# Softmax attention scored two tiles ahead, and linear attention with head pairs in one tile, in a six-stage transformer kernel

### Which function is being tuned?

```python
Q = (nx @ Wq.T).reshape(B, S, H, dk).transpose(0, 2, 1, 3)
Kc = nx @ Wkc.T
Vc = nx @ Wvc.T
scores = jnp.einsum('bhsd,btd->bhst', Q, Kc) * scale
attn = jax.nn.softmax(scores, axis=-1)
out = jnp.einsum('bhst,btd->bhsd', attn, Vc)
```

```python
q = l2norm(jax.nn.silu(short_conv(hidden_states @ Wq.T, conv_q)).reshape(b, l, h, dk))
k = l2norm(jax.nn.silu(short_conv(hidden_states @ Wk.T, conv_k)).reshape(b, l, h, dk))
v = jax.nn.silu(short_conv(hidden_states @ Wv.T, conv_v)).reshape(b, l, h, dk)
...
inter = jnp.einsum('bqhk,bhkv->bqhv', q_c, W)
qk = jnp.einsum('bqhd,bkhd->bhqk', q_c, k_c) * mask
intra = jnp.einsum('bhqk,bkhv->bqhv', qk, v_c)
W_new = W + jnp.einsum('bchk,bchv->bhkv', k_c, v_c)
...
gate = hidden_states @ Wg.T
return o * gate @ Wo.T
```

### Which lines change?

In the softmax attention the scores of two tiles are issued ahead instead of one, with three buffers f_S; VectorE takes the reciprocal of tile t before the mask of tile t+2.

In the linear attention:
- Two heads share a 32-row group of partitions. The queries are laid out twice per group (even head kept, odd head kept) with `t_par`, and the scores are 8 products of 32 contraction rows and 256 columns. The values are weighed by 8 products with 32 output rows and 256 columns, plus 2 for the start state; the result holds each channel under both heads' weights. ScalarE (`odd`) and VectorE (`pick`) take the right one, and TensorE turns it to tokens (`by_token`).
- VectorE masks in 2 instructions a tile instead of 4.
- The sums of squares are 8 products of 512 columns instead of 32 of 8 columns, with a square root over channels-on-partitions and 8 transpositions.
- The gate's 4 projection groups move behind the others, two of them into the loop.
- For three of the six convolutions ScalarE makes the first tap while it evicts, with the factor 1 + weight that GpSimd prepares.

```diff
-        f_S = [view(12 * K + 512 * j, 4, P) for j in range(2)]
+        f_S = [view(o, 4, P) for o in (12 * K, 12 * K + 512, 14 * K + 512)]
...
             sc(0)
+            sc(1)
             for t in range(TT):
-                if t + 1 < TT:
-                    sc(t + 1)
+                if t + 2 < TT:
+                    sc(t + 2)
                 turn(t)
                 if t:
...
             def soft(t):
-                st = f_st[t % 2]
+                st = f_st[t % 3]
                 dve.wait_ge(*S.at("f_s", t + 1))
-                if t >= 2:
-                    dve.wait_ge(*S.at("f_pt", t - 1))
-                nc.vector.tensor_tensor(f_S[t % 2].rearrange("p (o c) k -> p o c k", o=2),
+                if t >= 3:
+                    dve.wait_ge(*S.at("f_pt", t - 2))
+                nc.vector.tensor_tensor(f_S[t % 3].rearrange("p (o c) k -> p o c k", o=2),
                                         ps[:, 2 * (t % 2):2 * (t % 2) + 2, 0:2 * P].rearrange("p o (c k) -> p o c k", c=2),
                                         f_neg.unsqueeze(1).unsqueeze(1).broadcast_to([P, 2, 2, P]), ALU.add).then_inc(S["f_sm"], 1)
                 dve.wait_ge(*S.at("f_sm", t + 1))
-                ch.link(nc.vector.tensor_reduce(st[:, 2, :], f_S[t % 2], AX.X, ALU.max))
+                ch.link(nc.vector.tensor_reduce(st[:, 2, :], f_S[t % 3], AX.X, ALU.max))
                 nc.vector.tensor_scalar(st[:, 0, :], st[:, 2, :], -1.0, None, ALU.mult).then_inc(S["f_max"], 1)
             soft(0)
+            soft(1)
             for t in range(TT):
-                if t + 1 < TT:
-                    soft(t + 1)
                 dve.wait_ge(*S.at("f_exp", 4 * t + 4))
-                nc.vector.reciprocal(f_st[t % 2][:, 2, :], f_st[t % 2][:, 1, :]).then_inc(S["f_rec"], 1)
+                nc.vector.reciprocal(f_st[t % 3][:, 2, :], f_st[t % 3][:, 1, :]).then_inc(S["f_rec"], 1)
+                if t + 2 < TT:
+                    soft(t + 2)
                 if t >= 1:
                     heads_out(dve, t - 1)
...
-        t_qm = [view(26 * K + 2048 * j, DC, HPC, P) for j in range(2)]
-        t_S = [view(30 * K + 2048 * j, XH, P) for j in range(2)]
+        t_qm = [view(26 * K + 2048 * j, DC, 2, P) for j in range(2)]
+        t_odd = [view(26 * K + 512 + 2048 * j, DC, P) for j in range(2)]
+        t_oc = [view(26 * K + 768 + 2048 * j, DC, P) for j in range(2)]
+        t_S = [view(30 * K + 2048 * j, 4, DC, 2 * P) for j in range(2)]
...
-                                for n in range(4) for m in range(DC) for h in range(NH)], "a" * 16, list(range(8)))
-            pe.wait_ge(*S.at("tp_ev_a", 16))
+                                for n in range(3) for m in range(DC) for h in range(NH)], "a" * 12, list(range(8)))
+            pe.wait_ge(*S.at("t_hm", 2))
             for n in range(4):
                 pe.wait_ge(*S.at("t_sq", n + 1))
-                for t in range(TT):
-                    o = (n // 2) * P + t * XH + (n % 2) * HPC
-                    mm = nc.tensor.matmul(ps[:, 4, o:o + HPC], t_sq[n // 2][:, n % 2, t * P:(t + 1) * P], hmask,
+                for h in range(NH):
+                    mm = nc.tensor.matmul(ps[32 * n:32 * n + 32, 4 + h, :], t_hmask, half(t_sq[n // 2], n % 2, h),
                                           start=True, stop=True)
             mm.then_inc(S["t_ss"], 1)
+            pe.wait_ge(*S.at("tp_ev_a", 12))
             pe.wait_ge(*S.at("t_root", 1))
+            for t in range(TT):
+                mm = nc.tensor.transpose(ps[:, 6 + t // 4, (t % 4) * P:(t % 4 + 1) * P], t_sd2[:, t * P:(t + 1) * P], ident)
+            mm.then_inc(S["t_rT"], 1)
+            def gate(g):
+                m, h = g // 2, g % 2
+                if g >= 2:
+                    pe.wait_ge(*S.at("tp_ev_a", 12 + g - 1))
+                for k in range(DC):
+                    mm = nc.tensor.matmul(ps[:, (2 if g < 2 else 6) + h, :], t_w[3][:, k, m * P:(m + 1) * P], half(U[1], k, h),
+                                          start=(k == 0), stop=(k == DC - 1))
+                mm.then_inc(S["tp_mm"], 1)
+            gate(0)
+            gate(1)
             pe.wait_ge(*S.at("t_silu", 6))
+            pe.wait_ge(*S.at("tp_ev_a", 14))
             for t in range(TT):
                 for c in range(DC):
                     o = (t % 2) * D + c * P
-                    mm = nc.tensor.transpose(ps[:, 4 + (t // 2 + 1) % 4, o:o + P], t_x[2][:, c, t * P:(t + 1) * P], ident)
+                    mm = nc.tensor.transpose(ps[:, t // 2, o:o + P], t_x[2][:, c, t * P:(t + 1) * P], ident)
                 if t % 2:
                     mm.then_inc(S["t_vT"], 1)
-            pe.wait_ge(*S.at("t_rn", 1))
             for g in range(8):
-                n, c, h = g // 4, (g // 2) % 2, g % 2
+                h, n, c = g // 4, (g // 2) % 2, g % 2
+                pe.wait_ge(*S.at("t_rn", n + 1))
                 if g >= 4:
                     pe.wait_ge(*S.at("t_qk", g - 3))
                 for t in range(4 * h, 4 * h + 4):
-                    mm = nc.tensor.transpose(ps[:, g % 4, (t % 4) * P:(t % 4 + 1) * P],
+                    mm = nc.tensor.transpose(ps[:, 4 + g % 4, (t % 4) * P:(t % 4 + 1) * P],
                                              t_rep[:, n, t, c * P:(c + 1) * P], ident)
                 mm.then_inc(S["t_nrm"], 1)
             pe.wait_ge(*S.at("t_vev", 4))
+            pe.wait_ge(*S.at("t_qk", 4))
+            def sc(t):
+                pe.wait_ge(*S.at("t_qm", t + 1))
+                for c in range(DC):
+                    for r in range(4):
+                        if t and c == 0 and r % 2 == 0:
+                            pe.wait_ge(*S.at("t_mask", 2 * (t - 1) + r // 2 + 1))
+                        rows = slice(32 * r, 32 * r + 32)
+                        mm = nc.tensor.matmul(ps[:, r, c * D:(c + 1) * D], t_x[1][rows, c, t * P:(t + 1) * P],
+                                              t_qm[t % 2][rows, c].rearrange("p i q -> p (i q)"), start=True, stop=True)
+                        if c == DC - 1:
+                            mm.then_inc(S["t_s"], 1)
+            def weigh(t):
+                if t >= 2:
+                    pe.wait_ge(*S.at("t_oev", t - 1))
+                pe.wait_ge(*S.at("t_mask", 2 * t + 2))
+                for c in range(DC):
+                    cols = slice(c * D, (c + 1) * D)
+                    nc.tensor.matmul(ps[:, 4 + t % 2, cols], t_W0[:, c, :],
+                                     t_x[0][:, c, t * P:(t + 1) * P].unsqueeze(1).broadcast_to([P, 2, P]),
+                                     start=True, stop=False, skip_group_check=True)
+                    for r in range(4):
+                        o = c * P + 32 * r
+                        mm = nc.tensor.matmul(ps[32 * r:32 * r + 32, 4 + t % 2, cols], t_v[:, t, o:o + 32],
+                                              t_S[t % 2][:, r, c, :], start=False, stop=True, skip_group_check=True)
+                mm.then_inc(S["t_om"], 1)
+            def by_token(t):
+                pe.wait_ge(*S.at("t_pick", t + 1))
+                for c in range(DC):
+                    mm = nc.tensor.transpose(ps[:, 4 + t % 2, c * P:(c + 1) * P], t_oc[t % 2][:, c, :], ident)
+                mm.then_inc(S["t_tok"], 1)
+            sc(0)
             pe.wait_ge(*S.at("t_qk", 8))
...
             for t in range(TT):
                 if t + 1 < TT:
                     sc(t + 1)
...
+                if 1 <= t < 3:
+                    gate(t + 1)
+                weigh(t)
+                if t:
+                    by_token(t - 1)
+            by_token(TT - 1)
...
...
+            def copies(lo, hi):
+                for g in range(lo, hi):
+                    n, m, h = g // 4, (g // 2) % 2, g % 2
+                    act.wait_ge(*S.at("tp_mm", g + 1))
+                    dst = (t_raw + [t_g])[n]
+                    if 6 <= g < 12:
+                        act.wait_ge(*S.at("t_hm", 3))
+                        nc.scalar.activation(half(t_x[n], m, h), ps[:, g % 8, :], ACT.Copy, scale=t_tap[:, 2 * n + m:2 * n + m + 1])
+                    bank = g % 8 if n < 3 else (2 if g < 14 else 6) + h
+                    nc.scalar.copy(half(dst, m, h), ps[:, bank, :]).then_inc(S["tp_ev_a"], 1)
             def silu(n):
                 act.wait_ge(*S.at("t_conv", n + 1))
                 x = t_x[n // 2][:, n % 2, :]
                 nc.scalar.activation(x, x, ACT.Silu).then_inc(S["t_silu"], 1)
-            for n in range(4):
-                silu(n)
+            def square(n):
                 act.wait_ge(*S.at("t_silu", n + 1))
                 nc.scalar.activation(t_sq[n // 2][:, n % 2, :], t_x[n // 2][:, n % 2, :],
                                      ACT.Square).then_inc(S["t_sq"], 1)
+            copies(0, 6)
+            silu(0)
+            square(0)
+            copies(6, 8)
+            silu(1)
+            square(1)
+            copies(8, 10)
+            for n in (2, 3):
+                silu(n)
+                square(n)
+            copies(10, 12)
```

(107 more changed lines are left out.)

### What did one profiled run look like?

One profiled execution on the slowest core, in us unless ns is written; L12 is line 12 of the kernel. 1 busy time (PEld: TensorE's weight loads), 2 busy tenths in 40 slices (PEclk: granted clock), 3 DMA queues, 4 the chain that ended last, 5 costly groups with the idle time before them and its releaser, 6 DMA issues.

```text
span 1894.6 us, 24102 instructions
## 1 busy us (share of the span) xinstructions
PE 1665.3 (88%) x8807; PEld 801.0 (42%) x8824; DVE 1054.9 (56%) x1548; ACT 752.7 (40%) x1191; POOL 750.1 (40%) x484
## 2 busy tenths in 40 slices
PE   7999987968999999999988669999705979899998
PEld 4777754422222222222235344444402467544443
DVE  2444452558999999999972333222377553522121
ACT  1444422466766767767751221111414231121121
POOL 0444432078998999989972010000000032000000
PEclk8999986979999999999987669999856879699999
DMA  2111101012000001000004100110180100100110
GB/s 69 39 34 39 39 12 53 0 58 67 8 13 19 20 14 30 7 19 25 13 7 175 67 0 17 34 35 32 34 182 10 33 1 1 45 23 22 45 44 22
DMA packets 37896, 66.64 MB, mean 35 GB/s; under 512 B 13765, under 2 KB 24409, under 8 KB 36261
## 3 DMA queue, kind: packets, MB, share of 16 engines
q1 hardware_dynamic: 34612, 64.47, 11.6%
q10 hardware_dynamic: 3200, 1.07, 0.2%
HBM read 56.33 MB, written 9.20 MB: 35 GB/s over the span
## 4 chain that ended last, share of the span: by engine, by line
PE 53%; POOL 22%; issue 11%; DVE 9%; DMA 2%; ACT 1%; SPq 1%; DVEq 0%; POOLq 0%; ACTq 0%
POOL arena L1258 20%; PE ps L1478 6%; PE ps L2214 6%; PE ps L2225 6%; PE ps L201 4%; PE ps L1491 3%; PE ps L350 3%; PE ps L341 3%; PE ps L224 3%; PE ps L363 2%; PE ps L1989 2%; PE ps L376 2%; PE ps L2005 2%; PE ps L217 1%; PE ps L387 1%
## 5 line engine op out<-in xcount | busy, mean ns | idle before, releaser
L1258 POOL TENSOR_TENSOR arena<-arena 128x768 f32<-128x768 f32 x248 | 532.6, 2189 | 19.3 <-DVE arena L1175 19.3
L878 PE MATMUL ps<-arena 32*128 32x512 f32 x1520 | 315.5, 649 | 0.7 <-ACT arena L1063 0.7
L1178 DVE TENSOR_TENSOR arena<-arena,ps 128x1024 f32<-128x1024 f32 x248 | 301.8, 1217 | 10.8 <-POOL arena L1258 4.4
L2171 POOL TENSOR_TENSOR arena<-arena 128x1024 f32<-128x1024 f32 x16 | 29.9, 1897 | 431.5 <-DVE arena L2104 418.3
L1056 ACT ACTIVATE arena<-arena 128x1024 f32<-128x1024 f32 x124 | 131.1, 1057 | 135.3 <-DVE arena L1158 135.3
L1158 DVE TENSOR_TENSOR arena<-arena,ps 128x1024 f32<-128x1024 f32 x124 | 151.4, 1221 | 21.1 <-PE ps L889 8.4
L926 PE MATMUL ps<-arena 128*32 128x512 f32 (+15 forms) x1024 | 137.1, 608 | 9.4 <-DVE arena L1178 9.0
L1063 ACT ACTIVATE arena<-ps 128x1024 f32<-128x1024 f32 x124 | 127.1, 1025 | 22.1 <-PE ps L878 7.4
L1478 PE MATMUL ps<-arena 128*128 128x512 f32 x288 | 131.9, 602 | 1.0 <-ACT arena L1543 0.6
L1065 ACT ACTIVATE arena<-arena 128x1024 f32<-128x1024 f32 x124 | 131.1, 1057 | 3.9
L878 PEld LDWEIGHTS ps<-arena 32*128 32x128 f32 x1520 | 103.0, 185 | 66.5 <-issue 58.8
(11 more groups left out here) (307 smaller groups left out, 2388.4 us busy)
## 6 DMA issues: line engine op xcount, KB each, us to landing
arena<-ctxT SPq DMA_DIRECT2D x32, 257.0 KB, 3.0
arena<-ctxT SPq DMA_DIRECT2D x8, 1028.0 KB, 15.5
arena<-L_ffn_w SPq DMA_DIRECT2D x16, 512.0 KB, 4.3
arena<-ctx_rows SPq DMA_DIRECT2D x8, 960.0 KB
arena<-L_ffn_eW SPq DMA_DIRECT2D x8, 512.0 KB, 3.7
m_rows<-arena SPq DMA_DIRECT2D x12, 256.0 KB, 2.8
arena<-m_rows SPq DMA_DIRECT2D x32, 64.0 KB
m_yd<-arena SPq DMA_DIRECT2D x64, 32.0 KB, 2.3
```

The lines of the kernel that those rows point to most:

```text
L878: mm = nc.tensor.matmul(ps[:, bank + jj, :], weights[r], m_row[r, n // CH % 2, n % CH, :], start=start, stop=True)
L1178: nc.vector.tensor_tensor(m_h[:, u, n % 2], m_xa[:, u, n % 2], ps[:, bank:bank + 2, :], ALU.add).then_inc(S["m_use"], 1)
L1258: nc.gpsimd.tensor_tensor(x, x, m_h[:, u, (n - 1) % 2].rearrange("p j d -> p (j d)")[:, own], ALU.mult).then_inc(S["m_kept"], 1)
```

### What were the times without the change?

| what | us |
|---|---|
| median of 3 runs | 1894.87 |
| lowest and highest of them | 1893.93, 1897.09 |
| time of the profiled execution | 1896.26 |
| span in the profile | 1894.6 |
| softmax attention loop, by the chain of waits | 1061.5 to 1115.8 |
| linear attention, projection, by the chain of waits | 1488.7 to 1518.7 |
| linear attention, loop over tiles, by the chain of waits | 1549.2 to 1615.3 |
| linear attention, end of its last product | 1631.8 |

### Faster or slower?

New time over old: 0.9744, so faster.

| what | us |
|---|---|
| before, median of 4 runs | 1895.98 (1893.93 to 1897.67) |
| after, median of 4 runs | 1848.04 (1844.4 to 1848.79) |
| ratio | 0.9744, 95% interval 0.9727 to 0.9761 |
| span in the profile, before and after | 1894.6, 1846.2 |

What follows compares the result with a forecast made beforehand. The prediction took TensorE and the dependence between engines to bound both changed stretches. From 1894.9 us it took 12 off for softmax attention and 36 for linear attention, giving 1847 us, range 1830 to 1864.

Steps and rivals of the forecast that it cites:

- Softmax loop, 12 us forecast: Softmax attention loop: a tile falls from 6.9 to about 5.1 us, over 7 intervals 12 us off.
- the 6.9 us of a middle tile: Softmax loop before: one tile, 1077.96 to 1084.86, including scores 1.18 and mask and maximum 1.6 us.
- With scores two ahead, mask and maximum leave the chain: Softmax loop: scores, mask and maximum leave the chain of waits; what remains is about 5.1 us a tile.
- Ahead of the linear loop, 16 us forecast: Before the linear loop: sums of squares hide behind the convolutions, norms are done about 1533 instead of 1549, 16 us off.
- Linear loop, 26 us forecast: Linear attention's loop: VectorE sets the pace, about 40 us against 66, so 26 us off.
- TensorE at 3.0 us a tile and VectorE at 3.7: Linear loop: TensorE needs 3.0 us a tile; VectorE, with two masks, a wait and the pick, 3.7 and sets the pace.
- a falling clock stretching it to 4.3: Linear loop: TensorE idles and its clock falls a little, so a tile is taken as 4.3 us rather than 3.7.
- the two gate groups: Gate projection groups moved into the linear loop, expected to add 2 us to it.
- the weighing, forecast 1.7: Linear loop, TensorE's weighing of the values: expected to fall to 1.7 us a tile at full clock.
- 1520 records of 32-row products in 315.5 us: Linear attention: 32-row products run nearly four abreast, 1520 of 649 ns filling 315.5 us, 0.21 each.
- Tail, +6 forecast: After the linear loop: some 6 us longer, since variance, pick and scaling of the first half no longer hide.
- 36 for 32.7: Linear attention altogether: 16 us ahead of the loop plus 26 in it, less 6 in the tail, 36 us off.

### Why was the prediction right in its sum, and where its steps were off?

The forecast was 1847 us, and 1848.0 was measured. Main cause: two loops shortened by about the same amount, the linear attention's by narrow products in place of 512-column ones and one product per head (66.1 to 41.2 us, of which the tail behind it took 7.1 back), and the softmax attention's by a shorter chain per tile (54.3 to 37.3 us). The work ahead of the linear loop gave a third part (60.5 to 45.6 us). Putting only the softmax part into the kernel before gave 1878.7 us (-17.9), the reshaped linear loop beside it 1860.1 (-18.6), the work ahead of that loop and the gate's move 1848.0 (-12.1).

**Softmax loop, 12 us forecast, 17.0 measured.** The forecast kept normalisation, transposition, values, head copies and reciprocal in the chain, 5.1 us a tile, with TensorE's durations of the kernel before (1.12 and 1.71 us). Those belonged to a mean granted clock of 0.59. In the new loop TensorE's granted clock is 1.00 in the steady part, the transposition takes 0.67 us, and the values finish beside ScalarE's eviction and exponentials. What sets a tile is 0.58 of eviction, 1.17 of exponentials, 0.19, 1.05 and 0.67: 3.8 us with the hand-overs. Of the 1.3 us between 5.1 and 3.8, the clock explains 0.45 in the transposition. The rest is a path named wrongly: values and head copies (1.71 and 0.85) left it, and eviction and exponentials (1.75) came in. A second error hid part of this. The forecast took the 6.9 us of a middle tile for all seven intervals, but from the first normalisation to the last they averaged 6.28 us before (1065.88 to 1109.82) and 3.85 after (1064.10 to 1091.03), which is the 17.0.

**"With scores two ahead, mask and maximum leave the chain": a step that failed as it was put.** With scores two ahead and only VectorE's old order (mask of the next tile ahead of the reciprocal) the loop took 53.7 us, and 54.3 in the kernel before. With VectorE's old order the depth and the third buffer give almost nothing; the reciprocal's place in that order collects the gain. Whether it would do so without them is not shown: no run moved the reciprocal with scores one ahead and two buffers.

**Ahead of the linear loop, 16 us forecast, 14.9 measured.** The sums of squares did leave their place after the projection: with all the work ahead of the loop put back, the old 32 products among it, they stood in the chain with 13.8 us again, and the stretch took 61.8 us. But the three convolution passes given to ScalarE are no part of it. Put back on VectorE they changed nothing (1848.1 us), since two of the three run beside the sums of squares, and ScalarE pays for them with evictions ahead of the square roots.

**Linear loop, 26 us forecast, 24.9 measured, and the limit named wrongly.** The forecast had TensorE at 3.0 us a tile and VectorE at 3.7, with a falling clock stretching it to 4.3. The trace has TensorE busy without a gap from 1534.5 to 1551.3 at a clock of 1.00, 3.84 us a tile, and with 0.87 us of start-state products added to a tile it took just that much more. That the whole loop came within 1.1 us of the forecast is in part luck: the steady tile was shorter than 4.3 us, but the two gate groups took 1.91 us each where 2 us in all had been added, and the first tile's weighing ran at the lower clock and took 4.3 us. The mis-sized term of TensorE's tile is the weighing, forecast 1.7 and measured 2.40 us. Its ten products of 256 columns are four steps of 0.43 us, and each step paid 0.14 to 0.20 more where a product of 128 rows and columns follows narrow ones or the other way round. Sorted by kind the same products took 2.06 us. The Trainium skill, TensorEngine Tiling (Array Packing), Key Properties, says that a change of tiling mode, not of the tile, drains TensorE; the trace agrees that a change costs time, 0.17 us for each one taken away. What it shows beside that is the weight load. Behind the gate's full products the load of a start-state product begins 0.43 us ahead of the product (1531.38 and 1531.81), behind narrow ones both begin together (1541.10). The load records of the two kinds have a median of 0.19 and 0.11 us, close to the 0.20 and 0.14 paid. That narrow products overlap held: eight of 32 rows and 256 columns took 1.08 us, where one after another at 0.43 they would take 3.4. But the row it was read from did not show it. The forecast took 1520 records of 32-row products in 315.5 us for 1520 products of 0.21 us. A product is two records, so these are 760 of 0.42 us against 0.86 for a full one of the same length: two abreast and not four. The four-fold overlap was a lucky reading, which the linear loop then bore out.

**Tail, +6 forecast, +7.1 measured.** The statistics of the first half hid behind TensorE before; now variance, pick and scaling stand between the last mask and the second half's centring. With the reshaped loop alone the tail was 24.2 us as well, so it comes from the loop and not from the gate.

**Not in the forecast.** The chain between the two attentions grew by 3.0 us. In the traces 1.3 of it lie in the alignment stage, between its norm and the first step of its recurrence, where distances make a round trip by DMA (the way out took 9.04 us for 7.78), and 1.4 in the layer norm ahead of the projection, whose same instructions ran at a mean clock of 0.70 for 0.78. Neither piece is shown to come from the change: in the five traced kernels with the same code up to there (the kernel after and the four with a change in the linear attention alone), the same DMA took 7.7 to 9.0 us and the norm 13.3 to 14.7. The stretch as a whole took 374.7 to 377.2 us in the six traces with the new softmax loop and 372.9 and 371.7 in the two with VectorE's old order, so part of the 3.0 may be the price of a shorter loop; its cause stays open. The 1.8 us won ahead of the first change are not its doing. With 5 too little, 3.3 too much (36 for 32.7) and these two stretches, 3.0 longer and 1.8 shorter, the sum came out 1 us from the measured time: errors of opposite sign, and not a forecast right to 1 us.

### What carries over to other kernels?

In a loop over tiles that several engines pass, look for the small instruction of the chain that waits behind a larger one of the next tile on the same engine: here a reciprocal of 0.19 us behind 1.6 us of mask and maximum, and moving it, with the scores already two ahead, was worth 16.4 of the loop's 17.0 us and 11.9 us of the kernel's time. Where heads are narrow, lay them on row and column groups and count TensorE's columns, not its instructions, but add about 0.17 us for each change between full and narrow products (measured here at full clock) and sort them by kind. Take TensorE's durations at the clock of the loop that you are making, and give both levels in the range.

### What did the runs show of the hardware that was not expected?

The same stage runs at another mean clock from kernel to kernel, even where nothing ahead of it differs. In the layer norm after the linear attention, the same 16 products of one column (32 records) took 6.02 us in the kernel after,

```profile
1589.31 6.02 PE ps L226 x32
```

and 4.51 with the start-state products of the linear loop doubled (both from the chain of waits):

```profile
1593.80 4.51 PE ps L226 x32
```

The mean granted clock of that norm was 0.71 and 0.80; in the tail ahead TensorE had been busy for 14.0 of 24.5 us and 13.0 of 23.8. These two rows alone look like an effect of the changed loop. But the kernel after and the four kernels made from it by a change in the linear attention alone run the same code up to the layer norm ahead of that attention, and there the same 16 products took 4.95 to 6.27 us, at mean clocks of 0.77 to 0.70 over the norm. So over 1 us of difference arises without any change ahead, and a difference of 1 to 2 us in this kernel's time says little on its own. The Trainium skill, TensorE: Matmul & The Clock Gate, Part 1, says that the same kernel can show different numbers of products at the lower clock from run to run; that fits these rows. Whether a changed loop can shift the clock of the next stage as well stays open.

A start-state product of 256 columns took 0.63 us behind narrow products and 0.43 as a repeat. It also took 0.43 us, with other weights ahead of it, where it followed the gate's full products (1531.97 in the kernel after), so what counts is the kind of the product ahead and not that it is repeated. At full clock the columns are the whole cost only where the product ahead is of the same kind.
